# Zero matmuls on TensorE ahead of its waits in an eight-core two-layer transformer kernel

**Profile.** How to read it: one execution, slowest core, us unless ns; L and a number is a source line. 1 busy time by engine, 2 the same in 40 slices (tenths; PEclk the granted TensorE clock), 3 DMA queues, 4 the chain that set the end, 5 groups by cost and what they waited for, 6 DMA issues and landing times.

```text
span 1544.7 us, 16766 instructions; the slowest of 8 cores (1534.3 to 1544.7 us)
## 1 busy us (share of the span) xinstructions
PE 1269.1 (82%) x5130; PEld 515.0 (33%) x5130; DVE 1065.7 (69%) x1456; ACT 639.8 (41%) x1028; POOL 584.4 (38%) x347
## 2 busy tenths in 40 slices
PE   3989997545878999999999999984389994698699
PEld 1323332212323333333333333333134433122257
DVE  5999999588877777776777788864487713785112
ACT  5777685211333223232323233413136663067532
POOL 2777777311765555555546445620400000000000
PEclk7999999766999999999999999997689996589879
DMA  5666666200102101010101100100740001300000
GB/s 127 144 160 159 159 152 170 82 10 26 31 1 62 30 23 30 23 30 23 30 23 26 57 20 9 48 4 0 172 139 2 2 2 56 69 1 1 1 1 8
DMA packets 48084, 81.61 MB, mean 53 GB/s; under 512 B 10368, under 2 KB 17160, under 8 KB 47464
## 3 DMA queue, kind: packets, MB, share of 16 engines
q1 hardware_dynamic: 48000, 80.54, 20.6%
HBM read 68.47 MB, written 8.13 MB: 50 GB/s over the span
## 4 chain that ended last, share of the span: by engine, by line
PE 54%; DVE 18%; issue 11%; ACT 8%; POOL 4%; DMA 2%; SPq 1%; DVEq 0%; POOLq 0%; ACTq 0%
PE ps L1410 7%; PE ps L1383 7%; PE ps L1365 7%; PE ps L2359 5%; PE ps L1344 5%; PE ps L2331 4%; PE ps L2312 4%; DVE ps L759 3%; ACT shared L1535 3%; DVE n_MX L2493 3%; PE ps L2672 2%; PE ps L2681 2%; DVE s_MX L1707 2%; PE ps L1337 2%; PE ps L1369 2%
## 5 line engine op out<-in xcount | busy, mean ns | idle before, releaser
L1940 POOL TENSOR_TENSOR s_PA<-s_PA,shared 128x1024 f32<-128x1024 f32 x96 | 229.0, 2385 | 79.9 <-ACT shared L1535 72.2
L1535 ACT ACTIVATE shared<-ps 128x1024 f32<-128x1024 f32 x128 | 130.8, 1023 | 272.3 <-PE ps L1369 269.3
L2493 DVE TENSOR_REDUCE n_MX<-ps 128x1 f32<-128x512 f32 (+1 forms) x320 | 172.9, 599 | 67.0 <-PE ps L2312 47.6
L818 POOL TENSOR_TENSOR m_PR<-m_HH,m_CS 128x512 f32<-128x512 f32 x128 | 161.8, 1276 | 44.4 <-issue 15.0
L2428 ACT ACTIVATE n_P<-ps 128x512 f32<-128x512 f32 (+2 forms) x320 | 148.2, 535 | 66.5 <-PE ps L2334 43.6
L1707 DVE TENSOR_REDUCE s_MX<-ps 128x2 f32<-128x1024 f32 x128 | 147.2, 1194 | 3.2 <-PE ps L1353 3.1
L1365 PE MATMUL ps<-s_QK 64*128 64x512 f32 x512 | 140.4, 624 | 8.2 <-DVE XTB L1699 4.4
L550 PE MATMUL ps<-m_PR,ident 128*128 128x512 f32 x256 | 136.9, 621 | 8.0 <-POOL m_PR L818 7.5
L1699 DVE TENSOR_TENSOR XTB<-ps,s_GVJ 128x1024 f32<-128x1024 f32 x64 | 78.2, 1222 | 90.4 <-PE ps L1344 87.7
L1410 PE MATMUL ps<-s_OG,s_WO 128*128 128x512 f32 x256 | 127.2, 619 | 0.6 <-DVE s_OUTT L1751 0.5
L1383 PE MATMUL ps<-shared,s_V 128*64 128x512 f32 x512 | 126.1, 614 | 0.0
(11 more groups left out here) (365 smaller groups left out, 2005.4 us busy)
## 6 DMA issues: line engine op xcount, KB each, us to landing
m_CS<-m_rows_c SPq DMA_DIRECT2D x128, 256.0 KB, 3.8
m_BS<-m_rows_c SPq DMA_DIRECT2D x20, 256.0 KB, 5.6
s_WV<-in_s_v SPq DMA_DIRECT2D x8, 512.0 KB, 3.6
s_WO<-in_s_o SPq DMA_DIRECT2D x8, 512.0 KB, 4.0
g_w<-in_g_w SPq DMA_DIRECT2D x2, 2048.0 KB
s_TA<-XTB SPq DMA_DIRECT2D x56, 64.0 KB, 2.3
shared<-n_parts SPq DMA_DIRECT2D x5, 384.0 KB
n_KS<-n_parts SPq DMA_DIRECT2D x5, 384.0 KB
```

Of the source, the lines that this page charges most:

```text
L818: g.tensor_tensor(self.PR[n % 4][:, :], self.HH[n % self.NHH][:, :], self.CS[n % self.NCS][:, :], ALU.mult).then_inc(self.prod_done, 1)
L1535: s.activation(self.P[g % 4], ps, ACT.Exp).then_inc(*r.take(step))
L1940: g.tensor_tensor(PA, PA, P, ALU.add).then_inc(self.add_done, 1)
L2493: v.tensor_reduce(self.MX[:, q, hh, hp, t:t + 1], r.ap((*step, hh))[:, 0:width], AX.X, ALU.max).then_inc(*r.take((*step, hh)))
```

**Timings so far.**

| what | value |
| --- | --- |
| measured time, median of 2 runs | 1613.0 us (1558.09 and 1667.91) |
| the profiled execution's own time | 1546.73 us |
| its span, slowest core (all cores 1534.3 to 1544.7) | 1544.7 us |
| TensorE matmul busy | 1269.1 us, 82% |
| VectorE / ScalarE / GpSimd busy | 1065.7 / 639.8 / 584.4 us |
| mean granted TensorE clock of the cores | 0.912 to 0.927 |
| the chain that ended last | PE 54%, DVE 18%, issue 11%, ACT 8% |

**Reference program.**

```python
# x: (4, 1024, 128); L = 1024 rows, D = 128
for i in range(2):                       # Mamba layers, d_inner 256, d_state 16
    xz = x @ in_w.T; xr, z = split(xz)
    xc = silu(causal_conv4(xr)); dt, B, C = split(xc @ xw.T)
    h_t = exp(dt*A) * h_(t-1) + dt*B*xc; y = einsum(h, C) + xc*D
    x = (y * silu(z)) @ ow.T
# wide heads: 16 heads of 64, values and outputs gated over 8 experts, top 2; then a ReLU FFN
# narrow attention 1: 16 heads of 8, causal, rotated, with a distance term
# narrow attention 2: 16 heads of 8, full
# experts: y = sum_e onehot(top1)_e * (relu(h @ w1[e] + b1[e]) @ w2[e] + b2[e]), 8 experts, hidden 512
...
```

**Change tried.** A tile of bf16 zeros is set by GpSimd at the start. A helper multiplies it (128x128 by 128x512) into a PSUM bank that nobody reads at that time, a given number of times. It is called on TensorE at eleven kinds of places: three in the scan's opening (24, 12, 16 times), ahead of the wide heads' transposes (40), ahead of 15 of the first head pair's row products (5 each), ahead of a query/key projection (16), ahead of the first narrow projections' transposes (50), ahead of the first row product of both narrow attentions (90, 70), ahead of the second attention's transposes (22) and ahead of the experts' transposes (16). Each call stands at the head of its step, before that step's own waits. Ahead of the 50 there is a wait for the last read of the bank that they write.

```diff
--- before.py
+++ after.py
@@ -138,6 +138,7 @@
         self.rs = sb("ln_small", [128, 8, NT])
         self.X = sb("X", [128, NT, D])
         self.XTB = sb("XTB", [128, 4 * L])
+        self.blank, self.blank_done = sb("blank", [128, 640], BF16), sem("blank_done")
         self.x_in = [sem(f"x_in{p}") for p in range(2)]
         self.ident_in = sem("ident_in")
         self.pick, self.pick_in = sb("pick", [128, 2, 128]), sem("pick_in")
@@ -149,6 +150,11 @@
         self.own_v, self.own_a, self.own_g = sem("own_v"), sem("own_a"), sem("own_g")
         self.stored = sem("stored")
         self.own_count = self.own_count_a = 0
+
+    def keep_warm(self, pe, ps, count):
+
+        for _ in range(count):
+            pe.matmul(ps, self.blank[:, 0:128], self.blank[:, 128:640], start=True, stop=True)
 
     def own_columns(self, pe, ps, src, t):
 
@@ -474,11 +480,17 @@
 
     def tensor(self, pe):
         c, r = self.c, self.r
+        pe.wait_ge(c.blank_done, 1)
+        c.keep_warm(pe, r.slots[4], 24)
         pe.wait_ge(self.zeroed, 1)
         pe.wait_ge(c.ident_in, 16)
         for step in self.steps:
             kind, n = step[0], step[1]
             ps = r.ap(step) if step in r.q else None
+            if step == ("bc", 0):
+                c.keep_warm(pe, r.slots[4], 12)
+            if step == ("dbx", 0):
+                c.keep_warm(pe, r.slots[4], 16)
             if kind == "rows":
                 pe.wait_ge(self.norm_done, self.n("norm", n))
                 r.empty(pe, step)
@@ -793,6 +805,7 @@
 
     def gpsimd(self, g):
         r = self.r
+        g.memset(self.c.blank[:, :].bitcast(F32), 0.0).then_inc(self.c.blank_done, 1)
         g.memset(self.XT[0][:, 0:3], 0.0).then_inc(self.zeroed, 1)
         g.wait_ge(self.first_in, 16 * 3)
         g.wait_ge(self.taps_in, 16 * 4)
@@ -1297,10 +1310,16 @@
 
     def tensor(self, pe):
         c, r, n = self.c, self.r, self.n
+        warm = {("rows", 0): 40, ("qk", 0, 1, 1): 16, ("d_rows", 0): 50}
+        warm.update({("row", 0, 0, t, q): 5 for t in range(NT) for q in range(2) if t or q})
         for step in self.steps:
             kind, b = step[0], step[1]
             j = step[2] if len(step) > 2 else None
             ps = r.ap(step) if step in r.q else None
+            if kind == "d_rows":
+                pe.wait_ge(self.o_done, 16)
+            if step in warm:
+                c.keep_warm(pe, self.O, warm[step])
             if kind == "consts":
                 pe.wait_ge(self.consts_in, 16 * 5)
                 pe.wait_ge(self.selg_done, 1)
@@ -2222,11 +2241,18 @@
     def weights(self, s):
         return self.wf if s else self.wd
 
+    def warm_before(self):
+        first = [next(s for s in self.steps if s[0] == "row" and s[1] == n) for n in (0, 2)]
+        return {first[0]: 90, first[1]: 70, ("rows", 1): 22, ("g_rows", 0): 16}
+
     def tensor(self, pe):
         c, r = self.c, self.r
+        warm = self.warm_before()
         for step in self.steps:
             kind, n = step[0], step[1]
             ps = r.ap(step) if step in r.q else None
+            if step in warm:
+                c.keep_warm(pe, self.OB, warm[step])
             if kind == "rows":
                 pe.wait_ge(self.ln_out, 4 * self.ln("norm2", 1))
                 r.empty(pe, step)
```

**Predicted.** The change earns only where TensorE is the last wait at low clock; wide heads and scan already run near full clock. About 18 us gained, 12 lost: 6 under the profiled 1546.7; unprofiled slightly higher, so 1545 us, range 1525 to 1572.

**After the run.** Slower: a run takes 0.84% more time than it did.

The changed kernel takes 1567.73 us (median of 33 runs) beside 1560.37 us before (median of 32). The ratio is 1.0084, with a 95% interval of 1.0062 to 1.0107: slower by 0.8%, about 13 us. The profiled execution has a span of 1563.3 us (1552.3 to 1563.3 over the cores) where it was 1544.7.

The account below looks back on a forecast made before the run.

Parts of the forecast that it names:

- The 40: Zeros ahead of the wide heads' transposes, behind the wait for the constants: they lengthen the path by 11 us.
- The 90: Zeros ahead of the first narrow row product: end before their transfer lands, gain little as row maxima are bound by VectorE.
- The 70: Zeros ahead of the second attention's first row product: end before their transfer lands, neither cost nor much gain.
- adverse case: Low clock holds through the zeros: 40 take 17 us, five per row hold up VectorE, 90 overrun their transfer; 1580 us.
- The gains: Work behind the zeros, where TensorE is the last wait at low clock, runs at full clock: about 18 us in sum.
- the experts' opening: First expert product with router, bias and second product: 8 us gained, as 16 zeros fill most of the 5 us before.
- the second attention's projections: Four projections taking 3.78 us need half at full clock; with rows around them about 4 us gained.
- The gate, query and row work opening the wide heads: Work at the opening of the wide heads: 2 to 4 us gained.
- The first narrow projections: Projections of the first narrow attention: 1 to 2 us gained.
- The scan's opening: Start of the scan: 0 to 2 us gained; the 24 zeros at the start may delay first rows 1 to 3 us.

**Why the prediction was wrong.**

The change puts multiplications of zeros on TensorE in front of its waits, to keep its clock high. It was predicted to change next to nothing, a few us on the fast side (1545 us, 0.84 for within 2%); it is slower by 0.84% (ratio 1.0084, 1.0062 to 1.0107), 1567.7 us, inside the range of 1525 to 1572 and on the other side of the sum. Two steps failed: the cost of one call was put at nothing, and the gains were put far too large.

**The main cause.** Two of the calls lengthen the critical path, one by its whole time and one by what overruns its wait. Forty zeros ahead of the wide heads' transposes stand behind the wait that holds those transposes: the trace has 10.84 us of zeros between the ScalarE copy that ends the wait and the transposes. Ninety zeros ahead of the first narrow row product take 21.68 us, in a wait of 9.9, and delay the product by the rest. A kernel with only these two calls took 1.0150 of the time before (1.0092 to 1.0209), and the changed kernel without them, with the other 301 zeros, 0.9955 (0.9918 to 0.9992). Everything else in the change is worth less than what these two cost: it gave back about 4 us of some 22.

**The 40, right.** The prediction had these zeros behind the wait for the constants in TensorE's program, so that they lengthen the path, by 11 us; the trace has 10.84. Moved one step earlier, ahead of that wait, the same 40 cost nothing: 1.2 us from copy to transposes instead of 12.1.

**The 90, the first step that failed.** The prediction had the 90 zeros, and 70 more ahead of the second attention's first row product, "end before their transfers land", and put no cost on them. The 70 did end 4.25 us ahead of the landing; the 90 did not. The prediction gives no sum for them; they would fit into the 26.86 us that TensorE was idle before that product. But they belong to the next phase. All engines meet at a phase's end, and the last to arrive is the sync queue, which has a row of copies to issue. The trace before shows VectorE and GpSimd entering the phase at 1104.7 us, released by the sync queue, and TensorE's first product at 1114.58 when the transfer lands: 9.9 us, room for some 40 zeros and not for 90. The idle time of 26.86 us in TensorE's row was two waits, and only the second was open to the call. With the 90 taken out, the stretch up to that product fell from 48.9 to 37.7 us (median of the cores). The prediction named an overrun only in its adverse case, with a low clock as its reason; the granted clock was low for 4 us of the 21.7 (0.53 up to 1119) and 1.00 from then on, and they overran all the same.

**The gains, the second step that failed.** The sum held 18 us of them. 8 were to come from the experts' opening, "as 16 zeros fill most of the 5 us before it", and 4 from the second attention's projections. Neither came: the first expert product took 6.62 us (6.51 before), the four projection rows 3.78 as before. Zeros run as soon as TensorE reaches them, so they fill the beginning of a wait and leave its end idle, here 2.04 us ahead of the experts' transposes, and the granted clock was down to 0.55 in the product behind it. Filling most of a wait was worth little; the experts' opening, from the transposes to the second product of the first expert, became 1.7 us shorter. When three of the calls were made long enough to reach the release, the first expert product fell to 3.70 us on all cores and the four projection rows to 1.98 on six of eight, and the trace became 5.9 us shorter. Even then the experts' opening was 4.5 us shorter than before, not 8, and the stretch with the second attention's projections 0.6, not 4: both terms were too large even for a wait that is filled. "the default state is throttled, and activity releases the throttle", says the Trainium skill (TensorE: Matmul & The Clock Gate, What's actually happening); this trace agrees, with 0.50 granted in the transposes that followed 11.3 us of idling and 1.00 behind the zeros. The gate, query and row work opening the wide heads, put at 2 to 4 us, gave 3.8. The first narrow projections, put at 1 to 2, gave 0.1. The scan's opening, put at a gain of 0 to 2 us and a loss of 1 to 3 from the 24 zeros at the start, gained 2 to 3 us net: VectorE's first scan instruction started at 33.2 us before and at 29.9 to 31.5 us in the kernels with these zeros. Whether that lasts to the end of the scan can't be told, as its end varies by some 8 us between profiles.

**The account.** Foreseen: 12 lost, 18 gained. Found in the medians of the cores: 10.8 and 11.6 lost at the two places, 1.6 more in the two narrow attentions, 3.8 gained in the wide heads, 1.7 at the experts; 18.7 us net between the copy that opens the wide heads and the end. Medians of stretches do not add up to the last tenth. The 13 us of the timed runs are fewer. In the changed profile the stretch ahead of that copy was 2.7 us shorter, which fits the scan's opening but is also within the scatter of the profiles there; what makes the rest of the difference is not shown.

**The rival.** That zeros in general slow the kernel, by weight loads, a busier TensorE or its throttling, is refuted: 301 of them leave the time 0.45% below that of before, and the mean clock is higher in all kernels that have them (0.94 to 0.96 on a core, 0.91 to 0.93 before). Where that small gain comes from stays open: its interval comes close to 1, and behind the copy that opens the wide heads the trace of that kernel is as long as before; the 2 to 3 us of the scan's opening would be a part of it.

**What to carry to other kernels.**

Filler work must stand ahead of the wait that it is to fill in its engine's own order, and must be shorter than what is left of that wait when the engine can reach the call; where engines meet at a phase's end, count from the meeting, which the slowest queue sets, and not from the engine's last instruction. A clock is kept safely only by filler that reaches to the release: work out the count from both ends of the wait, since an idle rest of 2 us gave most of the gain away here. And before any of it, ask which low-clock stretch is bound by TensorE: at the row maxima, bound by VectorE, 90 zeros earned nothing.

**What the runs showed of the hardware.**

A rest of 2.04 us, after zeros at full clock, then four short transposes and a rest of 0.90 us, was followed by a product at half clock (6.62 us, where 3.44 is its time at full). With the first rest gone and 0.91 us still there it took 3.70 us, on all eight cores. The longer rest did not lose the clock without fail: in the five traces with those 16 zeros the product took 6.08 us or more on 39 cores and 3.70 on one, with the same rests (2.05 and 0.90 us). Ahead of the wide heads, rests of 1.12 to 1.62 us behind 40 zeros left the transposes at full clock on five cores, and rests of 2.51 and 3.62 us on two others did not.

Zeros count as work for the clock like other products: the 90, behind 16.57 us of idling, began at 0.53 granted (up to 1119) and ran at 1.00 from then on. With all eight cores running 431 more products, the granted clock rose from 0.92 to 0.95 on average and no core's mean fell.

The clock had a third level beside the two. On core 0 of the kernel before it was 0.81 from 395.5 to 403 us, with TensorE busy throughout, while core 4 was granted 1.00 in the same stretch. It came on cores 0 to 3 in both kernels, for 16 to 33 us in all of a core's 1540 to 1560, and no step of this account rests on it.
